# One tile shape for all attention-score products, and a second pass taken step by step

## The diff under test

The mask product of the first pass and the products of the second pass each had 128 weight columns. Both are now written as two products of 64 weight columns, one for each half of the output partitions, as the products at L896 already are. The second pass issues one step, the first-pass chunks that belong to that step, and its events, where two steps went together before. The order of the arithmetic inside a bank is kept.

```diff
-                    last = mm(places, ident_b[:, :], later_own[:, :].unsqueeze(1).broadcast_to([128, len(ends), P]),
-                              start=False, stop=True)
+                    for e in range(2):
+                        last = mm(places[P * e:P * e + P, :, :], ident_b[:, 0:P],
+                                  later_own[:, :].unsqueeze(1).broadcast_to([128, len(ends), P]),
+                                  start=False, stop=True)
...
-                    last = mm(bank2[n % RING][:, at:at + count], ka[:, h, 128 * i:128 * i + 128],
-                              qa[:, h, q0:q0 + count], start=True, stop=True)
+                    for e in range(2):
+                        k0 = 128 * i + P * e
+                        last = mm(bank2[n % RING][P * e:P * e + P, at:at + count], ka[:, h, k0:k0 + P],
+                                  qa[:, h, q0:q0 + count], start=True, stop=True)
...
-            for n in range(0, STEPS, 2):
+            for n in range(STEPS):
                 second(n)
-                second(n + 1)
-                for f in FP_AT[n] + FP_AT[n + 1]:
+                for f in FP_AT[n]:
                     first_pass(f)
                 events(n)
-                events(n + 1)
```

## The computation

```python
def attn(x, W_qkv, W_out):                       # x: layernorm of the input
    q, k, v = split(einsum('bsd,ndh->bnsh', x, W_qkv), 3)
    a = einsum('bnqh,bnkh->bnqk', q, k) / sqrt(8)
    a = softmax(a + causal_mask, axis=-1)
    out = einsum('bnqk,bnkh->bnqh', a, v).reshape(B, -1, S)
    return einsum('bds,nhd->bsd', out, W_out)
def ffn(x, W_r, W_k, W_v, mu_r, mu_k):           # x: layernorm again
    x_prev = x shifted by one token
    xr = mu_r * x + (1 - mu_r) * x_prev; xk = mu_k * x + (1 - mu_k) * x_prev
    return sigmoid(xr @ W_r) * (square(relu(xk @ W_k)) @ W_v)
x = x + attn(layernorm(x)); x = x + ffn(layernorm(x))
```

## Where the time went without the edit

| what | value |
|---|---|
| median of 3 executions | 122.69 us (122.65 to 122.71) |
| the profiled execution, its own time | 123.69 us |
| its span on the slowest core | 121.6 us (118.7 to 121.6 us over the cores) |
| PE (TensorE matmul) busy | 109.8 us, 90%, 888 instructions |
| PEld (weight loads) busy | 58.7 us, 48% |
| DVE (VectorE) busy | 82.2 us, 68% |
| ACT (ScalarE) busy | 57.5 us, 47% |
| chain that ended last | PE 66%, DVE 10%, SP queue 10%, ACT 4% |

### One profiled run, no edit

The page is one execution under the profiler, slowest core; times in us unless marked ns, Lnnn a source line. Parts: engine busy times, 40 slices in busy tenths (PEclk is TensorE's granted clock), DMA queues, the critical chain, the costliest instruction groups (busy, mean ns, idle before and its releaser), DMA issues.

```text
span 121.6 us, 2466 instructions; the slowest of 8 cores (118.7 to 121.6 us)
## 1 busy us (share of the span) xinstructions
PE 109.8 (90%) x888; PEld 58.7 (48%) x888; DVE 82.2 (68%) x228; ACT 57.5 (47%) x113; POOL 48.5 (40%) x110
## 2 busy tenths in 40 slices
PE   4998996994899999999999999999999889799880
PEld 4996631351225573334434434444354425399750
DVE  5882798895969839988569987479951202085552
ACT  4032532410433545643379743479657995411530
POOL 7599989950010212212123324136326353604000
PEclk9999999999756999999999999999999999999998
DMA  2990334433054332000000000000000000000002
GB/s 71 229 252 32 47 109 140 144 81 111 16 88 119 104 100 66 3 1 1 5 1 4 0 7 0 0 1 6 0 5 2 0 5 0 0 0 5 0 0 86
DMA packets 4651, 5.60 MB, mean 46 GB/s; under 512 B 1208, under 2 KB 2984, under 8 KB 4640
## 3 DMA queue, kind: packets, MB, share of 16 engines
q1 hardware_dynamic: 4532, 5.44, 16.8%
q10 hardware_dynamic: 108, 0.01, 0.1%
HBM read 2.04 MB, written 0.26 MB: 19 GB/s over the span
## 4 chain that ended last, share of the span: by engine, by line
PE 66%; DVE 10%; SPq 10%; ACT 4%; issue 3%; DMA 3%; POOL 1%; DVEq 0%; POOLq 0%; ACTq 0%
PE acc L986 15%; PE scores L896 14%; PE scores L1007 13%; SPq L382 10%; PE shared L834 7%; DVE part_max L672 5%; PE scores L903 4%; DMA ka<-k_parts 3%; PE shared L993 3%; ACT probs L568 2%; PE acc L941 2%; PE acc L934 1%; PE shared L910 1%; PE scores L849 1%; PE scores L1070 1%
## 5 line engine op out<-in xcount | busy, mean ns | idle before, releaser
L672 DVE TENSOR_REDUCE part_max<-scores 128x1 f32<-128x512 f32 (+1 forms) x72 | 46.5, 682 | 12.0 <-PE scores L903 9.0
L568 ACT ACTIVATE probs<-scores 128x512 f32<-128x512 f32 x72 | 38.9, 610 | 24.0 <-PE scores L1007 22.4
L472 POOL TENSOR_SCALAR_AFFINE_SELECT probs<-probs 128x128 f32<-128x128 f32 (+1 forms) x72 | 20.4, 283 | 54.3 <-ACT probs L568 54.2
L896 PE MATMUL scores<-ka,qa 128*64 128x512 bf16 (+3 forms) x192 | 27.9, 356 | 3.8 <-DMA ka<-k_parts 1.5
L1007 PE MATMUL scores<-qa,ka 128*128 128x64 bf16 (+7 forms) x128 | 23.5, 294 | 0.9 <-ACT probs L568 0.5
L986 PE MATMUL acc<-probs,va 128*32 128x512 f32 (+7 forms) x256 | 19.4, 412 | 0.0
L1007 PEld LDWEIGHTS scores<-qa,ka 128*128 128x128 bf16 x128 | 9.1, 99 | 13.5 <-ACT probs L568 7.4
L896 PEld LDWEIGHTS scores<-ka,qa 128*64 128x64 bf16 x192 | 8.2, 110 | 15.0 <-issue 7.0
L986 PEld LDWEIGHTS acc<-probs,va 128*32 128x32 f32 x256 | 6.6, 109 | 6.9 <-issue 4.7
L834 PE MATMUL shared<-ident 128*128 128x128 f32 x44 | 8.1, 372 | 1.6 <-POOL ident L399 1.6
L903 PE MATMUL scores<-later_own,ident_b 128*128 128x128 bf16 (+1 forms) x40 | 9.0, 225 | 0.0
(11 more groups left out here) (145 smaller groups left out, 117.8 us busy)
## 6 DMA issues: line engine op xcount, KB each, us to landing
ka<-k_parts SPq DMA_DIRECT2D x9, 128.0 KB
ka<-k_parts SPq DMA_DIRECT2D x9, 96.0 KB
qa<-q_parts SPq DMA_DIRECT2D x9, 64.0 KB
x<-x_keys SPq DMA_DIRECT2D x2, 256.0 KB, 3.7
qa<-q_parts SPq DMA_DIRECT2D x9, 48.0 KB
wr<-w_rest SPq DMA_DIRECT2D x1, 256.0 KB
x<-x_own SPq DMA_DIRECT2D x1, 256.0 KB, 4.9
out_x<-y SPq DMA_DIRECT2D x2, 128.0 KB, 1.8
```

Source lines behind the costliest of these rows:

```text
L472: g.affine_select(out=cols, in_=cols, compare_op=ALU.is_ge, fill=0.0, base=OWN, pattern=[[0, len(places)], [1, P]], channel_multiplier=-1) ...
L568: s.activation(probs[:, n % PSLOTS, :], bank2[n % RING][:, :], ACT.Exp, scale=SCALE).then_inc(exp_done, 1)
L672: v.reduce_max(dst, src, AX.X).then_inc(s1_read, 1)
L896: last = mm(bank[P * e:P * e + P, at:at + n], qa[:, 2 * p + e, P * j:P * j + P], ka[:, 2 * p + e, k0:k0 + n], start=at == 0, stop=not ends)
```

## A guess before measuring

The prediction took TensorE as the limit while both passes run: 7 us saved there by fewer shape changes, about 5 us kept after waits on the maxima, giving 117.4 us, range 115.0 to 120.0.

## Measured

New time over old: 0.9609, so faster.

The kernel after takes 0.9609 of the time before, 95% interval 0.9581 to 0.9637: 117.9 us (118.01 and 117.77 us in two executions) where the kernel before takes 122.69.

The account below looks back on a forecast made before the run.

Parts of the forecast that it names:

- TensorE sets the pace, and a change of shape costs about 0.12 us: While both passes run, about 35 to 85 us: TensorE busy 14.95 of 15 us; each group pays about 0.12 us when tile shape changes.
- About 0.15 us per step saved on TensorE, 7 us in the loop: Chain from 60 to 72 us, some 12 steps: about 15 of 22 shape changes go, 1.8 us; over 48 steps 7 us.
- Waits on the maxima eat 2 us, 5 remain: In the loop: steps of 0.85 us against about 0.79 us for VectorE alone bring waits; about 5 of 7 us kept.
- Behind the first pass little changes: Behind 85 us: only second-pass steps and value products left, ScalarE busy 11.23 of 15 us, so little changes.
- Extra loads hide: Second pass and mask product: the extra weight loads should hide behind the moving columns, as those of the first pass do.
- exposed loads: 128 additional loads, 99 ns each, unhidden behind short pieces: all exposed 12.7 us, kernel near 128 us; chance of slower 0.06.
- Single steps cost nothing: Second-pass loop: taking steps singly spreads the waits on the rings and should cost nothing.

## Afterwards

### Why the prediction was right, and which of its terms were off

**The main cause** of the measured 3.9% is that TensorE no longer changes its tile shape between the score products, above all around the mask product. With the mask product alone split into two products of 64 columns the kernel took 118.54 us (ratio 0.9691, the whole change 0.9609). With the whole change but the mask product left at 128 columns it took 121.2 us (ratio 0.9945).

**TensorE sets the pace, and a change of shape costs about 0.12 us: right, but not from the start of the loop.** The prediction read the cost from pairs of steps that took 0.43 us behind the same shape and 0.54 us behind another. With single steps in the old shapes, the same columns with two more changes per pair of steps, the pair and its two chunks took 1.32 us instead of 1.09, and the kernel 125.0 us instead of 122.1. Behind 54 us the waits on VectorE were not the limit before: with VectorE's reads cut in half from there on, 18 steps of the old kernel stayed at 17.78 us. Ahead of that the prediction gave TensorE too much: on core 5 of the kernel before the chain of waits runs over VectorE from 43.7 to 50.0 us.

```profile
43.73 1.29 DVE part_max L672 x2
...
49.42 0.61 DVE part_max L672
```

**About 0.15 us per step saved on TensorE, 7 us in the loop: too much.** Eighteen steps took 17.78 us before. With VectorE's reads cut in half the new kernel needs 15.72 us for them, so TensorE saved 2.06 us, 0.114 us per step, or 5.5 us for 48 steps if all were alike. The chain of these 18 steps has 38 changes of shape before and 18 after, so a change came to 0.10 us on average. The prediction counted 15 changes gone in 12 steps, which would be 22 or 23 in 18 steps instead of 20; but the 12 us that it counted hold seven pairs of second-pass steps, 14 and not 12. It also left out that steps taken singly separate the transposes of the maxima from the value products that used to follow them in the same shape.

**Waits on the maxima eat 2 us, 5 remain: right in kind, with other sizes.** Eighteen steps take 16.19 us in the new kernel (16.11 on two other cores) and 15.72 us with half reads: 0.4 to 0.5 us, some 1.0 to 1.3 us over 48 steps if all of them were alike. On core 5 the value product behind the last chunk starts at 80.15 us instead of 85.13: 5.0 us ahead (4.6 on cores 0 and 3), which is the sum that the prediction kept.

**Behind the first pass little changes: missed.** From that value product to the last transposes the kernel before took 19.62 us, the new one 20.85 us, so 1.2 us of the lead is given back. Chain of waits, core 5, before:

```profile
85.13 1.00 PE acc L986 x8
...
86.67 0.44 PE shared L993 x4
...
104.75 0.66 PE shared L993 x4
```

After:

```profile
80.15 0.99 PE acc L988 x8
...
81.48 0.59 PE shared L995 x4
...
101.00 0.66 PE shared L995 x4
```

The second-pass product of 128 columns had the shape of the transposes there (L993, L995), and now has not: a transpose group takes 0.59 us instead of 0.44. With the mask product split alone this stretch is again 19.62 us; with both splits and steps in pairs it is 20.23 us. So about half of the loss belongs to the split of the second pass and half to single steps.

**The time came out near the forecast (117.9 us against 117.4) partly by luck.** The shortest span of a core fell by 3.6 us (118.7 to 115.1), core 5's by 3.7 (119.8 to 116.1), but the time by 4.8, since it counts the slowest core. Beside the experiments the slowest core of the kernel before lay 0.3 to 2.2 us behind the quickest in an execution, with the longest of these spans, 120.9 us, at a granted clock of 0.970; in the two executions of the new kernel it lay 0.5 and 0.8 us behind. The prediction has no term for this spread, and it made good most of the 1.2 us lost at the end. Why the new kernel's cores lie closer together is not shown.

**Extra loads hide: right.** There are 128 more of them for the second pass, 108 ns each, and steps with four products run in 0.22 us, as long as their columns alone. The way to a slower kernel that the prediction named, exposed loads, didn't happen.

**Single steps cost nothing: right only beside the splits.** In the old shapes they cost 2.4%. With both splits, steps in pairs took 117.86 us (ratio 0.9631, interval 0.9588 to 0.9674), which can't be told from the whole change. Pairs save 0.6 us at the end; why that shows as 0.3 us in the shortest span of a core (114.8 against 115.1 us) and not in their time stays open; in the loop they are no faster, 16.17 us for 18 steps.

### What to carry to other kernels

When TensorE is the limit, list its groups in program order with their weight shapes and count the changes: here each cost 0.10 to 0.12 us, about half of the 0.22 us that a whole chunk takes. The smallest product may be the one to reshape: the mask product held 128 columns at most, but it stood between products of another shape, and bringing it alone into their shape gave 3.1%. Count the neighbours on both sides, since a new shape that suits one neighbour can part from another, as with the transposes at the end.

### What was not expected of the hardware

The two halves of the mask product take 0.06 us together for 128 columns each, and 0.03 us for 64, where the whole product took 0.16 and 0.14: most of its time had been the change (0.10 and 0.11 us). The same columns cost the same in one tile of 128 or two of 64: two second-pass steps took 0.43 us behind their own shape before, and one takes 0.22 us now. TensorE's busy share hides all this: 17.73 of 17.78 us before, 16.10 of 16.19 us after, both full, while the work per step fell by 9%.
